# An attention and mixture-of-experts layer: the mean of the projection weights moved to ScalarE, the key split on VectorE, half of the query split on GpSimd, and the score units reordered

## The diff under test

In the head, ScalarE reads the weights once and gets their row sums times -1/128; the subtraction of the mean becomes a second product into the same PSUM bank with that column broadcast. The product of the queries' weights is put behind the products of the keys. The tables are requested after ScalarE's first Exp, and the large weights after the tables have landed. The split of the keys goes from ScalarE and GpSimd to VectorE, with ScalarE making the repeated parts; the split of the second half of the queries goes from VectorE to GpSimd. Warm-up products before the first scores go from 28 to 25. In the middle, group 3 has two chains of maxima (A, BC) and no longer three, the units come in another order, and copies are dealt out anew between VectorE and ScalarE.

```diff
@@ -62,22 +62,21 @@
 PROB_TILES = 11
 
 
-CHAINS = (("A", "BC"), ("A", "BC"), ("A", "BC"), ("A", "B", "C"))
-SCORE_ORDER = [("max", 0, "C"), ("max", 0, "B"), ("max", 1, "A"), ("max", 1, "B"), ("max", 1, "C"), ("exp", 0, "C"),
-               ("max", 0, "A"), ("exp", 0, "B"), ("max", 3, "A"), ("exp", 1, "A"), ("max", 2, "C"), ("exp", 1, "C"),
-               ("max", 2, "B"), ("exp", 0, "A"), ("max", 3, "B"), ("exp", 1, "B"), ("max", 2, "A"), ("exp", 3, "A"),
-               ("max", 3, "C"), ("exp", 2, "C"), ("exp", 2, "B"), ("exp", 3, "B"), ("exp", 2, "A"), ("exp", 3, "C")]
+CHAINS = (("A", "BC"), ("A", "BC"), ("A", "BC"), ("A", "BC"))
+SCORE_ORDER = [("max", 0, "C"), ("max", 0, "A"), ("max", 0, "B"), ("max", 1, "A"), ("max", 1, "C"), ("max", 2, "C"),
+               ("exp", 0, "A"), ("max", 1, "B"), ("exp", 0, "B"), ("max", 2, "A"), ("exp", 0, "C"), ("max", 2, "B"),
+               ("exp", 1, "A"), ("max", 3, "C"), ("exp", 1, "C"), ("max", 3, "B"), ("exp", 1, "B"), ("max", 3, "A"),
+               ("exp", 2, "A"), ("exp", 2, "C"), ("exp", 2, "B"), ("exp", 3, "B"), ("exp", 3, "C"), ("exp", 3, "A")]
 MAX_UNITS = [(g, u) for kind, g, u in SCORE_ORDER if kind == "max"]
 EXP_UNITS = [(g, u) for kind, g, u in SCORE_ORDER if kind == "exp"]
-MAX_READS = [(0, "C"), (0, "B"), (1, "A"), (1, "B"), (1, "C"), (0, "A"), (3, "A"), (2, "C"), (2, "B"), (3, "B"), (2, "A"), (3, "C")]
-EXPS = [(0, "C"), (0, "B"), (1, "A"), (1, "C"), (0, "A"), (1, "B"), (3, "A"), (2, "C"), (2, "B"), (3, "B"), (2, "A"), (3, "C")]
-VALUE_ORDER = [(0, "BC"), (1, "A"), (0, "A"), (1, "BC"), (3, "A"), (2, "C"), (2, "B"), (3, "B"), (2, "A"), (3, "C")]
-POOL_SPLITS = [(0, "BC"), (1, "A"), (1, "BC"), (0, "A"), (3, "A"), (2, "BC"), (3, "B"), (2, "A"),
-               (3, "C")]
+MAX_READS = [(0, "C"), (0, "A"), (0, "B"), (1, "A"), (1, "C"), (2, "C"), (1, "B"), (2, "A"), (2, "B"), (3, "C"), (3, "B"), (3, "A")]
+EXPS = [(0, "A"), (0, "B"), (0, "C"), (1, "A"), (1, "C"), (1, "B"), (2, "A"), (2, "C"), (2, "B"), (3, "B"), (3, "A"), (3, "C")]
+VALUE_ORDER = [(0, "A"), (0, "BC"), (1, "A"), (1, "BC"), (2, "A"), (2, "B"), (2, "C"), (3, "B"), (3, "A"), (3, "C")]
+POOL_SPLITS = [(0, "A"), (0, "BC"), (1, "A"), (1, "BC"), (2, "A"), (2, "BC"), (3, "BC"), (3, "A")]
 DVE_SPLITS = []
-TURNED = [("q", 0, ""), ("q", 1, ""), ("q", 3, ""), ("q_max", 0, "BC"), ("q", 2, ""), ("q_max", 1, "A"),
-          ("q_max", 1, "BC"), ("q_max", 0, "A"), ("q_max", 3, "A"), ("q_max", 2, "BC"), ("q_max", 3, "B"), ("q_max", 2, "A"),
-          ("q_max", 3, "C"), ("out", 0, "")]
+TURNED = [("q", 0, ""), ("q", 1, ""), ("q", 2, ""), ("q_max", 0, "A"), ("q_max", 0, "BC"), ("q", 3, ""),
+          ("q_max", 1, "A"), ("q_max", 1, "BC"), ("q_max", 2, "A"), ("q_max", 2, "BC"), ("q_max", 3, "BC"), ("q_max", 3, "A"),
+          ("out", 0, "")]
 FIRST_READS = (slice(0, 2), slice(2, 4))
...
             sp.dma_start(x_sb[:, 2:KT, :], x[:, 2:KT, :]).then_inc(x_in[1], 16)
+            sp.wait_ge(tab_in, 16)
+            sp.dma_start(row_sb[:, :], rows.to_broadcast([P, E + NE])).then_inc(row_in, 16)
             sp.dma_start(wbig[:, :], w_big).then_inc(big_in, 16)
-            sp.dma_start(row_sb[:, :], rows.to_broadcast([P, E + NE])).then_inc(row_in, 16)
...
-            pool.wait_ge(k_high, 1)
-            nc.gpsimd.tensor_tensor(rest_k[:, :, :], rk[:, :, :], k_slots[:, :, 0, :], ALU.subtract).then_inc(rest_k_done, 1)
-            pool.wait_ge(k_mid, 1)
-            nc.gpsimd.tensor_tensor(k_slots[:, :, 2, :], rest_k[:, :, :], k_slots[:, :, 1, :], ALU.subtract).then_inc(k_low, 1)
-
+            n_step, n_split = 0, 0
+
+            def split_second():
+
+                r = half_rows(1)
+                pool.wait_ge(rq_done, 2)
+                nc.gpsimd.tensor_copy(q_slots[:, r, 0, :], rq[:, r, :]).then_inc(q_high, 1)
+                pool.wait_ge(q_high, 2)
+                nc.gpsimd.tensor_tensor(rest_q[:, r, :], rq[:, r, :], q_slots[:, r, 0, :], ALU.subtract).then_inc(rest_q_done, 1)
+                pool.wait_ge(rest_q_done, 2)
+                nc.gpsimd.tensor_copy(q_slots[:, r, 3, :], rest_q[:, r, :]).then_inc(q_mid, 1)
+                pool.wait_ge(q_mid, 2)
+                nc.gpsimd.tensor_tensor(q_slots[:, r, 5, :], rest_q[:, r, :], q_slots[:, r, 3, :], ALU.subtract).then_inc(q_low, 1)
...
-            pool.wait_ge(k_low, 1)
-            repeat_parts(1)
+            split_second()
+            split_max(0, "A")
             split_max(0, "BC")
             split_max(1, "A")
             split_max(1, "BC")
-            split_max(0, "A")
+            split_max(2, "A")
+            split_max(2, "BC")
+            split_max(3, "BC")
             split_max(3, "A")
-            split_max(2, "BC")
-            split_max(3, "B")
-            split_max(2, "A")
-            split_max(3, "C")
             centre_weights()
...
             act.dma_start(wa[:, :], w_a).then_inc(wa_in, 16)
+            nc.scalar.activation(warm_out[:, :], nc.const_aps.tensor(0.0, [P, 1], F32), ACT.Exp)
             act.dma_start(tab[:, :], tables).then_inc(tab_in, 16)
 
-            nc.scalar.activation(warm_out[:, :], nc.const_aps.tensor(0.0, [P, 1], F32), ACT.Exp)
-
+            act.wait_ge(wa_in, 16)
+            nc.scalar.activation(wa_scaled[:, :], wa[:, 0:P], ACT.Copy, scale=-1.0 / E, accum_out=wa_less[:, :]).then_inc(wa_summed, 1)
             for half in range(2):
                 act.wait_ge(xt_full, half + 1)
                 nc.scalar.activation(x_t[:, 2 * half * P:2 * (half + 1) * P], bank(half)[:, 0:2 * P], ACT.Copy).then_inc(xt_done, 1)
-            act.wait_ge(wqkv_full, 1)
+
+            act.wait_ge(wkv_full, 1)
             nc.scalar.activation(wqkv[:, P:P + 2 * G * D], bank(6)[:, 0:2 * G * D], ACT.Copy).then_inc(wkv_done, 1)
+            act.wait_ge(wq_full, 1)
             nc.scalar.activation(wqkv[:, 0:P], bank(7)[:, 0:P], ACT.Copy).then_inc(wq_done, 1)
 
+            def repeat_keys():
+                act.wait_ge(k_high, 1)
+                nc.scalar.activation(k_slots[:, :, 3:6:2, :], k_slots[:, :, 0:1, :].to_broadcast([P, KT * G, 2, D]), ACT.Copy)
+
+            def repeat_middle_keys():
+                act.wait_ge(k_mid, 1)
+                nc.scalar.activation(k_slots[:, :, 4, :], k_slots[:, :, 1, :], ACT.Copy).then_inc(k_repeated, 1)
...
-            act.wait_ge(rk_done, 1)
-            nc.scalar.activation(k_slots[:, :, 0:6:5, :], rk[:, :, :].rearrange("p r (o d) -> p r o d", o=1)
-                                 .to_broadcast([P, KT * G, 2, D]), ACT.Copy)
-            nc.scalar.activation(k_slots[:, :, 3, :], rk[:, :, :], ACT.Copy).then_inc(k_high, 1)
+            repeat_keys()
+            repeat_middle_keys()
             repeat_high(0)
-            act.wait_ge(rest_k_done, 1)
-            nc.scalar.activation(k_slots[:, :, 1:5:3, :], rest_k[:, :, :].rearrange("p r (o d) -> p r o d", o=1)
-                                 .to_broadcast([P, KT * G, 2, D]), ACT.Copy).then_inc(k_mid, 1)
             repeat_mid(0)
...
             values()
+            second_keys()
             copy_queries(1)
-            second_keys()
+            repeat_high(1)
+            repeat_mid(1)
+            copy_queries(2)
+            copy_maxima(0, "A")
+            copy_maxima(0, "BC")
+            exp_unit(0, "A")
             copy_queries(3)
-            copy_maxima(0, "BC")
+            exp_unit(0, "B")
+            copy_maxima(1, "A")
             exp_unit(0, "C")
-            copy_queries(2)
-            exp_unit(0, "B")
             copy_maxima(1, "BC")
             exp_unit(1, "A")
-            copy_maxima(0, "A")
             exp_unit(1, "C")
-            exp_unit(0, "A")
-            copy_maxima(3, "A")
             exp_unit(1, "B")
-            exp_unit(3, "A")
+            copy_maxima(2, "BC")
+            exp_unit(2, "A")
             exp_unit(2, "C")
             exp_unit(2, "B")
             exp_unit(3, "B")
-            exp_unit(2, "A")
+            exp_unit(3, "A")
             exp_unit(3, "C")
...
-            def token_stats(half):
-                dve.wait_ge(x_in[half], 16)
-                for t in (2 * half, 2 * half + 1):
-                    nc.vector.bn_stats(st1[:, t, :], x_sb[:, t, :]).then_inc(bn1_done, 1)
-
-            token_stats(0)
-            dve.wait_ge(wa_in, 16)
-            nc.vector.tensor_reduce(wa_sum[:, :], wa[:, 0:P], AX.X, ALU.add).then_inc(centring, 1)
-            dve.wait_ge(centring, 1)
-            nc.vector.tensor_scalar(wa_mean[:, :], wa_sum[:, :], -1.0 / E, None, ALU.mult).then_inc(centring, 1)
-            dve.wait_ge(centring, 2)
-            nc.vector.tensor_scalar(wa_centred[:, :], wa[:, 0:P], wa_mean[:, 0:1], None, ALU.add).then_inc(centring, 1)
-            token_stats(1)
+            for t in range(KT):
+                dve.wait_ge(x_in[t // 2], 16)
+                nc.vector.bn_stats(st1[:, t, :], x_sb[:, t, :]).then_inc(bn1_done, 1)
...
+            def key_high():
+                dve.wait_ge(rk_done, 1)
```

(177 more changed lines are left out.)

## What the kernel has to compute

```
# x: (4, 512, 128); 16 query heads and 4 key heads of width 8; low-rank q (64) and kv (32)
n = layernorm(x)
q = rope(n @ Wqa @ Wqb)
k, v = split(n @ Wkva @ Wkvb);  k = rope(k)
w = softmax(causal(q @ k.T * 8**-0.5))
x = x + (w @ v) @ Wout + bout
n = layernorm(x)                                   # and then 8 experts:
for e in range(8):
    h = relu(n @ wi.T + bi + (n @ lora_A[e].T) @ lora_B[e].T)
    out += gate[e] * (h @ wo.T + bo)               # gate from the top 2 of a softmax router
x = x + out
```

## Baseline

| | |
|---|---|
| time, median of 3 | 50.53 us (50.52 to 50.66) |
| profiled execution: its own time | 50.85 us |
| its span, slowest core (all cores) | 49.1 us (48.0 to 49.1) |
| granted TensorE clock, by core | 0.994 to 1.000 |
| PE busy | 42.9 us (88%) |
| VectorE busy | 31.1 us (63%) |
| ScalarE busy | 25.4 us (52%) |
| GpSimd busy | 17.8 us (36%) |

### One profiled run, no edit

The page is one execution under the profiler, slowest core; times in us unless marked ns, Lnnn a source line. Parts: engine busy times, 40 slices in busy tenths (PEclk is TensorE's granted clock), DMA queues, the critical chain, the costliest instruction groups (busy, mean ns, idle before and its releaser), DMA issues.

```text
span 49.1 us, 1520 instructions; the slowest of 8 cores (48.0 to 49.1 us)
## 1 busy us (share of the span) xinstructions
PE 42.9 (88%) x591; PEld 28.9 (59%) x593; DVE 31.1 (63%) x107; ACT 25.4 (52%) x57; POOL 17.8 (36%) x69
## 2 busy tenths in 40 slices
PE   3999999989696977979999999999799699999900
PEld 1335646954433853557757876796555468789800
DVE  3206922479689999997799771523185996549130
ACT  0650323027398426999968696963347714950000
POOL 3989299503612273664156743330005000000000
PEclk9999999999999999999999999999999999999999
DMA  0399696000000000000000000000000000000012
GB/s 0 68 287 121 153 279 271 19 0 0 0 0 0 13 7 0 0 0 7 13 0 0 0 13 0 0 13 7 0 0 0 0 0 0 0 0 13 0 29 78
DMA packets 1128, 1.71 MB, mean 35 GB/s; under 512 B 128, under 2 KB 992, under 8 KB 1120
## 3 DMA queue, kind: packets, MB, share of 16 engines
q1 hardware_dynamic: 720, 1.32, 11.5%
q10 hardware_dynamic: 400, 0.28, 2.3%
HBM read 1.47 MB, written 0.13 MB: 33 GB/s over the span
## 4 chain that ended last, share of the span: by engine, by line
PE 74%; DVE 12%; issue 3%; ACT 3%; POOL 2%; DVEq 1%
PE ps L1047 15%; PE ps L1019 11%; PE ps L1192 7%; PE ps L985 7%; PE ps L897 6%; PE ps L1184 4%; DVE neg_max L681 4%; PE ps L962 3%; PE ps L1199 3%; PE ps L993 2%; PE ps L1055 2%; PE ps L1067 2%; PE ps L1159 1%; PE ps L1168 1%; PE ps L1145 1%
## 5 line engine op out<-in xcount | busy, mean ns | idle before, releaser
L681 DVE TENSOR_REDUCE neg_max<-ps 128x2 f32<-128x512 f32 (+3 forms) x16 | 12.2, 817 | 0.6 <-PE ps L969 0.6
L1047 PE MATMUL ps<-const-bfloat16-1.0 128*128 128x512 bf16 x33 | 11.3, 467 | 1.0 <-PEq L1270 0.8
L479 ACT ACTIVATE probs<-ps 128x1024 f32<-128x1024 f32 (+1 forms) x12 | 10.2, 881 | 1.8 <-PE ps L993 1.8
L1047 PEld LDWEIGHTS ps<-const-bfloat16-1.0 128*128 128x128 bf16 x35 | 3.8, 115 | 4.3 <-issue 2.7
L1019 PE MATMUL ps<-probs,v_aug 128*32 128x64 f32 (+2 forms) x256 | 5.9, 235 | 0.0
L1019 PEld LDWEIGHTS ps<-probs,v_aug 128*32 128x32 f32 x256 | 4.6, 109 | 1.0 <-issue 0.2
L897 PE MATMUL ps<-ident_b,q_parts 128*128 128x128 bf16 x32 | 4.0, 222 | 1.0 <-DVE q_parts L643 0.4
L985 PE MATMUL ps<-q_max_t,k_t 64*128 64x128 bf16 (+1 forms) x72 | 4.2, 224 | 0.4 <-ACT q_max_t L457 0.3
L962 PE MATMUL ps<-k_t,q_t 64*128 64x256 bf16 (+3 forms) x32 | 4.0, 299 | 0.5 <-ACT q_t L449 0.5
L897 PEld LDWEIGHTS ps<-ident_b,q_parts 128*128 128x128 bf16 x32 | 2.0, 97 | 3.5 <-issue 2.3
L372 POOL CAST q_parts<-neg_max 128x2 bf16<-128x2 f32 (+2 forms) x9 | 1.8, 198 | 5.7 <-DVE neg_max L681 5.5
(11 more groups left out here) (151 smaller groups left out, 78.8 us busy)
## 6 DMA issues: line engine op xcount, KB each, us to landing
wbig<-w_big SPq DMA_DIRECT2D x1, 902.0 KB, 7.3
x_sb<-x SPq DMA_DIRECT2D x2, 128.0 KB, 3.4
tab<-tables ACTq DMA_DIRECT2D x1, 112.5 KB, 3.6
wa<-w_a ACTq DMA_DIRECT2D x1, 96.0 KB, 3.4
row_sb<-rows SPq DMA_DIRECT2D x1, 68.0 KB, 7.3
y<-y_sb SPq DMA_DIRECT2D x1, 64.0 KB, 1.6
y<-y_sb ACTq DMA_DIRECT2D x1, 64.0 KB, 1.6
```

Source lines behind the costliest of these rows:

```text
L479: nc.scalar.activation(probs[:, g, :, UNIT_PLACES[u], :], score_banks(("exp", g, u))[:, :, 0:n].rearrange("p i (s c) -> p i s c", c=P), AC ...
L681: last = nc.vector.tensor_reduce(neg_max[:, g, block, :], score_banks(("max", g, u))[:, :, at:at + (block + 1) * P], AX.X, ALU.max, negate ...
L1047: nc.tensor.matmul(bank(warm_bank)[:, 0:cols], nc.const_aps.tensor(1.0, [P, P], BF16), nc.const_aps.tensor(1.0, [P, cols], BF16), start=Tr ...
```

## Timing with the edit

The edit saved 0.62% of the run time.

| | before | after |
|---|---|---|
| time, median of the compared executions | 50.84 us (20) | 50.45 us (7) |
| ratio after to before | | 0.9938 (0.991 to 0.9965) |
| profiled execution: its own time | 50.85 us | 50.54 us |
| its spans, by core | 48.0 to 49.1 us | 47.1 to 48.7 us |
| median of these spans | 48.8 us | 47.6 us |

The change makes the kernel faster by 0.6%, some 0.3 us, where 0.8 us were forecast. One remark on the numbers: in 13 of the 20 executions of the changed kernel a core had a mean granted clock of about 0.965 and the time was 51.2 to 51.4 us, so the median of all 20 is 51.25 us, above that of the kernel before, and the ratio compares the other seven.

What follows compares the result with a forecast made beforehand. Bounds: TensorE's list until the queries (10.19 us), VectorE's until first maxima (14.89 us), then VectorE and later TensorE in the middle. Minus 0.9 (maxima at 14.0 us) plus 0.1 lost gives minus 0.8: 49.75 us, range 49.2 to 50.5 us.

Steps and rivals of the forecast that it cites:

- The keys about 1.2 us earlier: Head, TensorE: fewer warm-up products and the queries' join moved away, less a second pass, bring the keys 1.2 us earlier.
- two warm-up products at 0.43 us: Head, TensorE ahead of the keys' products: two warm-up products are taken away, at 0.43 us.
- the queries' join at 0.41 us: Head, TensorE: the join of the queries' weights is taken away from ahead of the keys' products, 0.41 us.
- the two shorter products: Head, TensorE: two shorter warm-up products ahead of the keys' products are also taken away; no size given.
- The second pass of the keys' join: Head, TensorE: added ahead of the keys' products, an estimate of 0.3 us.
- The queries give 0.8 us of that back: Head, TensorE: queries carry their join's second pass (0.4 us), gaining only 0.3 to 0.5 us, to about 9.8 us.
- From the queries' rotation to the first maxima: Head, VectorE: first half of queries split at about 12.6 us, first maxima at 14.0 instead of 14.89 us.
- Middle and tail unchanged but for 0.1 us: After the head: the middle carries the earlier start through, 0.1 us is lost on the way, the tail is unchanged.
- The split of the queries' second half on GpSimd: Strongest contrary case: it delays the maxima's split, TensorE stalls, 1.2 us in all, ending at 50.9 us; slower: 0.10.
- The level of 49.75 us: Whole kernel: predicted time after the change, range 49.2 to 50.5 us.
- The rivals: Experiments' other explanations: new unit order eats the gain, loads gave it, or warm-ups before queries' transposes hold it back; no chances.

## Review

### Why the direction was right and the size wrong

The main cause of the measured outcome: on the core that sets the time the keys come 0.62 us earlier and the queries then 0.14 us later, because the join of their weights (the product of the two low-rank matrices) now stands behind the keys' products and takes two passes. VectorE's freed list makes up 0.49 us from there to the first maxima. That leaves 0.35 us, which middle and tail pass on. Without the second passes the change would give about three times as much: with the mean subtracted on VectorE again, and each join a single pass, the ratio to before went from 0.9938 (0.991 to 0.9965) to 0.9819 (0.9772 to 0.9866), about 0.6 us, and on like cores the queries' rotation started at 9.50 in place of 9.97 us.

The forecast in its own terms was 1.2 us (keys) less 0.8 us (queries) plus 0.5 us (up to the first maxima) less 0.1 us (middle), 0.8 us in all. Measured on the slowest core: 0.62 less 0.76 plus 0.49 less 0.03, 0.32 us.

- **The keys about 1.2 us earlier: this step failed; it was 0.62 us.** The forecast's priced terms give 0.97 us (two warm-up products at 0.43 us and the queries' join at 0.41 us, less 0.3 us for the second pass), and 0.2 us is left for the two shorter products, to which it gave no price. Three terms were mis-sized.
  - The two products at 0.43 us each should have brought the joins forward by 0.86 us; it was 0.55 us (6.77 to 6.22 us). The first saved 0.25 us: the transposes behind it had to wait for the tokens, which VectorE had from 4.17 us on this core; TensorE's first weight load of them began at 4.25 us and the first product at 4.28 us, on the other cores by 4.13 us. So the first pair stands on the path for 0.61 us, against 0.43 us before. The second saved 0.30 us: in the profile before, the core reached 2.4 GHz within the pair, so its two products took 0.73 us.
  - The second pass of the keys' join was estimated at 0.3 us. On the slowest core the join went from 0.36 to 0.81 us, 0.45 us. The second pass itself took 0.22 us; the rest is the first one, 0.59 in place of 0.36 us, as it now began before the core had reached 2.4 GHz.
  - The two shorter products, ahead of the keys' products, saved 0.12 us in place of 0.2 us. On the list they are 0.44 us (three took 0.76 us, the one left 0.32 us), but a wait of 0.08 us for ScalarE's copy shows up behind them and the eight products of the keys go from 0.84 to 1.08 us. In the kernel before, the first weight load of the eight begins 0.22 us ahead of the first product, after the change 0.03 us. With the two put back, the stretch from the join to the end of the keys' products was 1.60 us in place of 1.48 us on every core.
- **The queries give 0.8 us of that back: right, 0.76 us.** From the end of the keys' products to the queries' rotation it was 1.05 us, and after 1.81 us: the join of 0.63 us and one more warm-up product of 0.32 us, less 0.20 us in the small products of the norm's factors between them, of which 0.12 in place of 0.32 us stand bare. But with 0.62 us in hand in place of 1.2 us, the forecast 9.8 us became 10.33 us.
- **From the queries' rotation to the first maxima, 4.2 us forecast: 4.12 us, right by two errors that cancel** (4.61 us before). VectorE's part, up to the split of the first half of the queries, was forecast to grow to 2.8 us (9.8 to 12.6 us) by the split of the keys, and took 2.42 us (10.33 to 12.75 us), against 2.52 us before. The first of the four operations fell into a wait ahead of the queries; the other three took 0.52 us from start to start (0.13 to 0.20 us each, though listed at 0.22 and 0.28 us); 0.4 us moved out, as forecast, and two pauses between dependent operations became 0.2 us shorter in all. From there to the first maxima 1.4 us were forecast and 1.70 us measured, against 2.09 us before: the keys were copied 0.94 us sooner and the split of the queries' second half left VectorE, but VectorE then idles 1.09 us. Five warm-up products hold the queries' transposes for 0.28 us of it; with two in their place the stretch from the rotation took 3.84 us. The forecast 14.0 us became 14.45 us. Of the 14.89 us that it started from, 0.09 us were no gain to be had: the maxima of the kernel before began at 14.80 us.
- **Middle and tail unchanged but for 0.1 us: right in sum.** From first maxima to the end of the middle 18.26 us before and 18.29 us after; from there to the last write of y 13.39 and 13.38 us. The split of the queries' second half on GpSimd did not stall the middle, as had been feared. The reason was less simple than "it keeps its work": the old order of units behind the new head took 18.76 us, because the third unit had to wait for copies by ScalarE.
- **The level of 49.75 us** stood also on a before of 50.53 us, the median of three; 20 executions of it have 50.84 us, which is 0.3 us of the distance to the measured 50.45 us.
- **Not seen in the forecast: the moment at which the clock rises does not move forward with the work.** The forecast took the slowest core's 0.43 us for a product, rightly for that core, but there TensorE still reached 2.4 GHz only past 6.2 us after the change, as before it (between 6.04 and 6.77 us). What is taken away ahead of that moment lets the work behind it begin at 1.2 GHz. Cores that rise earlier gained more: the one that rises at about 3.6 us has a span of 48.0 us in the profile before and 47.1 us in the one after. The median core's span was 47.8 us over the seven compared executions, and 48.5 and 48.6 us for the kernel before on the two chips of the experiments, while the slowest core's went from 49.1 to 48.7 us.

The rivals: the new order of loads, put alone into the kernel before, gave nothing (ratio 1.0004, 0.9974 to 1.0034). The order of units does not eat the gain: behind the new head the middle is 0.47 us shorter with it than with the old one, though how much of that comes from copying the keys' second half early was not tried.

### What to carry to other kernels

A filler product (a warm-up) in front of a wait is not worth its own length; here two of 0.44 us were worth 0.12 us. Before counting its removal, look for the copy and the weight load that run behind it, and price only what would then stand bare. Where the time is that of the slowest of several cores, forecast for that core, with the durations it has there, and ask what would move into the stretch at the lower clock and how early the inputs are there. Price an added operation by the distance from its start to the next one's, and not by its listed length. When one engine's list is freed, look for the next list that feeds the same point; here the queue of TensorE ahead of the queries' transposes took over at once.

### What the runs showed of the hardware

TensorE's pace at the start differs from core to core in one execution. All eight cores begin the same warm-up products at 0.76 us, and the step from 0.43 to 0.21 us for each comes between about 3.5 and past 6.2 us in the changed kernel, though the granted clock column reads 1.00 all the while. In that early stretch the duration of a known product tells the level, and the column does not.

With fewer filler products in the head a core can lose the level again. With two in place of five warm-up products ahead of the queries' transposes, core 6 was fast at 5.9 us and fell back (windows of TensorE and others, granted clock behind the busy times):

```profile
8.00:9.00 1.00, 1.00 (x11) 0.76 (x11) 0.89 (x5) 0.28 (x1) 0.40 (x2) 1.00 0.62 187
9.00:10.00 1.00, 1.00 (x17) 0.88 (x16) 0.22 (x2) 0.42 (x1) 0.00 (x0) 0.52 0.93 385
10.00:11.00 1.00, 0.66 (x4) 0.43 (x4) 0.82 (x6) 0.00 (x0) 0.00 (x0) 0.50 0.71 296
```

The fall came at about 9.0 us, ahead of the edited place, so these three products did not cause it; it came after a stretch of short fp32 products with one 512-column product between them; half the level is 1.2 GHz. A core with a mean of about 0.965 was in 13 of 20 executions of the changed kernel and in 8 of 10 with these three products fewer, in none of 32 of the kernel before on the chips of the experiments, and in none of ten with three in place of one warm-up products ahead of the keys' products. So those two products, which cost 0.12 us, most likely keep the level. It is not proven, as the changed kernel was not run beside them in the same session and on the same chip. In the run with single-pass joins no core fell in four executions either, so the longer run of short products may have a part in it; that was not separated.
